# A transformer block in three stages: the head of a stage is computed inside the stage ahead of it

**Profile.** The page is one execution under the profiler, slowest core; times in us unless marked ns, Lnnn a source line. Parts: engine busy times, 40 slices in busy tenths (PEclk is TensorE's granted clock), DMA queues, the critical chain, the costliest instruction groups (busy, mean ns, idle before and its releaser), DMA issues.

```text
span 1402.9 us, 21978 instructions
## 1 busy us (share of the span) xinstructions
PE 1307.5 (93%) x7914; PEld 1108.9 (79%) x7914; DVE 1023.7 (73%) x1387; ACT 749.9 (53%) x932; POOL 323.5 (23%) x206
## 2 busy tenths in 40 slices
PE   5899999997699999987899899999999999999997
PEld 4789999997578888775578778888888888888885
DVE  5567666774435665634499749999999999999994
ACT  3555555553234343412221338777777777777772
POOL 0244433331012212101232101222222222222212
PEclk9899999999699999988899999999999999999999
DMA  7233233220201100101620159999999999999971
GB/s 239 74 96 91 88 89 88 89 85 1 53 30 31 60 30 30 60 0 54 267 72 29 38 199 420 413 398 361 384 361 384 363 378 364 368 380 370 374 277 33
DMA packets 79693, 263.79 MB, mean 188 GB/s; under 512 B 6888, under 2 KB 43144, under 8 KB 54920
## 3 DMA queue, kind: packets, MB, share of 16 engines
q1 hardware_dynamic: 76072, 254.90, 49.0%
q0 software_dynamic: 3584, 8.39, 2.6%
HBM read 254.68 MB, written 8.59 MB: 188 GB/s over the span
## 4 chain that ended last, share of the span: by engine, by line
PE 44%; issue 4%; DVE 3%; DMA 1%; ACT 1%; DVEq 0%; SPq 0%; POOLq 0%; ACTq 0%; POOL 0%
PE ps L43 14%; PE ps L45 14%; PE ps L44 14%; PE ps L1342 2%; DVE c_best_at L1562 1%; DMA c_slots<-in_wu 1%; PE ps L1327 0%; DVE c_score L1568 0%; PE ps L1291 0%; DVE c_hs L1553 0%; DMA c_s_raw<-in_su 0%; DVE c_slots_lo L1613 0%; DVE c_xn L1517 0%; ACT all_xth L1430 0%; DVE c_hsl L1580 0%
## 5 line engine op out<-in xcount | busy, mean ns | idle before, releaser
L1613 DVE TENSOR_TENSOR c_slots_lo<-c_slots,c_weh 128x2048 fp32r<-128x2048 f32 x128 | 287.6, 2286 | 10.8 <-ACT c_weh L1464 10.8
L1464 ACT ACTIVATE c_weh<-c_slots 128x2048 fp32r<-128x2048 f32 x128 | 238.0, 1907 | 2.7 <-DMA c_slots<-in_wg 1.6
L43 PE MATMUL ps<-c_weh,c_xgtl 128*128 128x512 f32 x512 | 205.4, 401 | 0.0
L45 PE MATMUL ps<-c_weh,c_xgth 128*128 128x512 f32 x512 | 199.9, 390 | 0.0
L44 PE MATMUL ps<-c_slots_lo,c_xgth 128*128 128x512 f32 x512 | 199.4, 390 | 0.0
L1464 ACT ACTIVATE c_wdh<-c_slots 128x2048 fp32r<-128x2048 f32 x64 | 122.9, 1920 | 135.1 <-PE ps L45 135.1
L1613 DVE TENSOR_TENSOR c_slots_lo<-c_slots,c_wdh 128x2048 fp32r<-128x2048 f32 x64 | 146.2, 2284 | 0.0
L45 PEld LDWEIGHTS ps<-c_weh,c_xgth 128*128 128x128 f32 x512 | 96.1, 188 | 21.0
L44 PEld LDWEIGHTS ps<-c_slots_lo,c_xgth 128*128 128x128 f32 x512 | 96.4, 188 | 18.3
L43 PEld LDWEIGHTS ps<-c_weh,c_xgtl 128*128 128x128 f32 x512 | 96.3, 188 | 17.9
L1708 POOL TENSOR_TENSOR c_pool_stand<-ident 128x1 f32<-128x1 f32 x16 | 31.8, 1986 | 335.8 <-DVE c_eo L1623 335.8
(11 more groups left out here) (258 smaller groups left out, 3506.5 us busy)
## 6 DMA issues: line engine op xcount, KB each, us to landing
c_slots<-in_wg SPq DMA_DIRECT2D x64, 1024.0 KB, 7.1
c_slots<-in_wu SPq DMA_DIRECT2D x64, 1024.0 KB, 7.5
c_slots<-in_wd SPq DMA_DIRECT2D x64, 1024.0 KB, 7.0
ctxT_raw<-in_ctxT SPq DMA_DIRECT2D x32, 385.5 KB, 3.3
ctx_raw<-in_ctx SPq DMA_DIRECT2D x32, 384.0 KB, 3.2
b_wqk_raw<-in_attn_wq SPq DMA_DIRECT2D x10, 256.0 KB, 3.0
b_wqk_raw<-in_attn_wk SPq DMA_DIRECT2D x10, 256.0 KB, 3.4
b_wv_raw<-in_attn_wv SPq DMA_DIRECT2D x9, 256.0 KB, 4.2
```

The lines of the kernel that those rows point to most:

```text
L43: pe.matmul(out, wl, xh, start=start, stop=False)
L45: return pe.matmul(out, wh, xh, start=False, stop=stop)
L1464: act.activation(hi, slots[n][:, a], ACT.Copy).then_inc(we_hi[a], 1)
L1613: dve.tensor_tensor(slots_lo[n][:, a], slots[n][:, a], hi.bitcast(F32), ALU.subtract).then_inc(we_lo[a], 1)
```

**Timings so far.**

- median of 3 runs: 1408.93 us (1404.24 to 1409.94)
- the profiled execution, its own time: 1404.68 us
- its span: 1402.9 us
- TensorE matmul busy: 1307.5 us (93%), 7914 instructions
- VectorE busy: 1023.7 us (73%)
- ScalarE busy: 749.9 us (53%)
- GpSimd busy: 323.5 us (23%)
- mean granted TensorE clock: 0.962
- mean DMA rate: 188 GB/s

**Reference program.**

```python
x = x + xattn(_layernorm(x), ctx_768, mask, W_q, W_k, W_v, W_o, b_o)   # 8 heads of 64, 257 context rows of 384 per sequence
x = x + attn(_layernorm(x), wq, wk, wv, wo, rel_bias)                  # 16 heads of 64, bias by relative position
x = x + ffn(_layernorm(x), gate_w, Wg, Wu, Wd, Sg, Su, Sd)             # shared expert (1024) and 16 experts (2048)

# attn
scores = einsum('bhqd,bhkd->bhqk', q, k) + compute_bias(rel_bias, s, s)
out = einsum('bhqk,bhkd->bhqd', softmax(scores), v).reshape(b, s, 1024) @ wo
# ffn
scores = softmax(flat_x @ gate_w.T).T
topk_weight, topk_idx = top_k(scores, 128)          # each expert takes its 128 best tokens
h = gelu(xg @ Wg.T) * (xg @ Wu.T); eo = (h @ Wd.T) * topk_weight
out = scatter_add(eo) + (gelu(x @ Sg.T) * (x @ Su.T)) @ Sd.T
```

**Change tried.** The last group of stage A now also computes stage B's head for token groups 0 to 6, stage B's bias and the split of its first query and key weights. The output projection of stage B computes stage C's head for token groups 0 to 6, writes these normalised tokens to memory, and splits the gate and the first shared weights. Group 7 alone is normalised and transposed in the new stage, between products that use the other groups. In stage B the high and low parts of the first seven head pairs for the first projected group are made within the last pair, so that 21 of its 24 matmuls need no result of that pair. The bias product has 32 output rows, copied four times, where it had 128. In stage A some splits on ScalarE and VectorE swap places in every group (`split_probs` ahead of `split_ctx`, `normalise(3)` ahead of `split_absorbed`), and the order of the first loads changes. The buffers are laid out anew, and the loops of stage B's output projection are unrolled.

```diff
@@ stage A, TensorE @@
+                def bias_products(half):
+                    pe.wait_ge(rel_in, 32)
+                    pe.wait_ge(max_ready, B - 1)
+                    for j in range(half * S // 2, (half + 1) * S // 2):
+                        mm = pe.matmul(ps[0:S, 0, j * SH:(j + 1) * SH], nxt.onehot[:, j, :], nxt.rel[:, :], start=True, stop=True)
+                    mm.then_inc(bias_ps, 1)
+
+                def turn_next(g):
+                    pe.wait_ge(next_xn, g + 1)
+                    if g >= 2:
+                        pe.wait_ge(next_lo, g - 1)
+                    else:
+                        pe.wait_ge(max_ready, B)
+                    for k in range(KD):
+                        mm = pe.transpose(ps[:, 1 + g % 2 * 2, k * P:(k + 1) * P], nxt.xn[:, g % 2, k * P:(k + 1) * P], ident[:, :])
+                    mm.then_inc(next_ps, 1)
...
                     if not last:
                         absorb(g + 1, 0)
+                    else:
+                        bias_products(0)
                     attend(g, 1)
...
                     turn_probs(g, 3)
                     if not last:
                         scores(g + 1, 0)
+                    else:
+                        turn_next(0)
+                        turn_next(1)
                     attend(g, 3)
                     if not last:
                         scores(g + 1, 1)
+                    else:
+                        turn_next(2)
+                        turn_next(3)
                     values(g)
                     if not last:
                         scores(g + 1, 2)
+                    else:
+                        for n in range(4, G - 1):
+                            turn_next(n)
@@ stage A, ScalarE @@
                     split_out(g, 1)
+                    split_probs(g, 2)
                     split_ctx(g, 3)
-                    split_probs(g, 2)
...
+                    else:
+                        act.wait_ge(bias_ps, 2)
+                        for n in range(BPG):
+                            act.activation(nxt.bias[n * S:(n + 1) * S, :, :].rearrange("p h j -> p j h"), ps[0:S, 0, :].rearrange("p (j h) -> p j h", h=SH), ACT.Copy).then_inc(bias_turned, 1)
                     split_out(g, 2)
+                    split_probs(g, 3)
                     if not last:
                         split_ctx(g, 4)
-                    split_probs(g, 3)
...
@@ stage B, TensorE @@
-                steps(pe, G // 2, step)
-
-                pe.wait_ge(rel_in, 32)
-                for j in range(S):
-                    mm = pe.matmul(ps[:, 7, j * SH:(j + 1) * SH], onehot[:, j * P:(j + 1) * P], rel[:, :], start=True, stop=True)
-                mm.then_inc(bias_ps, 1)
-                pe.wait_ge(wqk_lo, 1)
-                pe.wait_ge(bias_ready, 1)
-                for half in range(2):
-                    pe.wait_ge(xt_lo, 4 * half + 4)
-                    projected(0, 0, half)
-                    projected(0, 1, half)
+                projected(0, 0, 0)
+                projected(0, 1, 0)
+                pe.wait_ge(xn_ready, 1)
+                for k in range(KD):
+                    mm = pe.transpose(ps[:, 0, k * P:(k + 1) * P], xn[:, 1, k * P:(k + 1) * P], ident[:, :])
+                mm.then_inc(xt_ps, 1)
+                pe.wait_ge(xt_lo, 1)
+                projected(0, 0, 1)
+                projected(0, 1, 1)
...
+                pe.wait_ge(part_lo, 1)
+                project(0, range(NP - 1))
+                pe.wait_ge(fin_lo, 1)
+                project(0, [NP - 1]).then_inc(proj_ps, 1)
+                for g in range(1, G):
+                    pe.wait_ge(fin_lo, g + 1)
+                    if g >= 2:
+                        pe.wait_ge(x_done, g - 1)
+                    project(g, range(NP)).then_inc(proj_ps, 1)
+                    if g >= 2:
+                        turn_next(g - 2)
+                turn_next(G - 2)
@@ stage B, VectorE, output projection @@
+                for g in range(G):
                     dve.wait_ge(proj_ps, g + 1)
+                    dve.tensor_tensor(x[:, g, :], x[:, g, :], ps[:, g % 2, :], ALU.add).then_inc(x_done, 1)
+                    if g + 2 < G:
+                        split_heads(g + 2, slice(0, NP))
+                    if g < G - 1:
+                        dve.wait_ge(x_done, g + 1)
+                        dve.bn_stats(stats[:, g, :], x[:, g, :]).then_inc(next_bn, 1)
+                        dve.wait_ge(next_bn, g + 1)
+                        dve.bn_aggr(mv[:, g, :], stats[:, g, :]).then_inc(next_mv, 1)
+                        dve.wait_ge(next_mv, g + 1)
+                        dve.tensor_scalar(rstd[:, g:g + 1], mv[:, g, 1:2], EPS, None, ALU.add).then_inc(next_var, 1)
+                    if g:
+                        center_next(g - 1)
+                    if g >= 2:
+                        split_next(g - 2)
+                split_next(G - 2)
@@ stage C, TensorE @@
-                steps(pe, G // 2, step)
-                pe.wait_ge(gate_lo, 1)
-                pe.wait_ge(xt_lo, G)
-                for half in range(2):
+                def logits(half):
                     at = slice(half * 512, (half + 1) * 512)
                     for k in range(KD):
                         mm = products(pe, ps[0:E, 4 + half, :], (gateh[:, k, :], gatel[:, k, :]), (xth[:, k, at], xtl[:, k, at]), k == 0, k == KD - 1)
+                    return mm
+
+                logits(0)
+                pe.wait_ge(xn_ready, 1)
+                for k in range(KD):
+                    mm = pe.transpose(ps[:, 6, k * P:(k + 1) * P], xn[:, 1, k * P:(k + 1) * P], ident[:, :])
+                mm.then_inc(xt_ps, 1)
+                hidden(0, 0, [0])
+                pe.wait_ge(xt_lo, 1)
+                mm = logits(1)
                 mm.then_inc(logit_ps, 1)
...
-                hidden(0, 0)
+                hidden(0, 0, [1])
```

More of the change, by code:

```diff
@@ L462, in group @@
                     exponentials(g, 3)
+                    if last:
+                        act.wait_ge(next_var, 1)
+                        act.activation(nxt.rstd[:, 0:G - 1], nxt.rstd[:, 0:G - 1], ACT.Sqrt).then_inc(next_std, 1)
                     if not last:
@@ L486, in group @@
                         act.activation(aoh[s * DH:(s + 1) * DH, :, :], ps[0:DH, 4 if s else 7, :].rearrange("p (m n) -> p m n", m=XP), ACT.Copy).then_inc(ao_hi, 1)
+                    if last:
+                        for n in range(4, G - 1):
+                            split_next(n)
                 def roots(half):
@@ L638, in group @@
                     masked_max(g, 3)
-                    if not first:
+                    if last:
                         measure(g - 1)
+                        dve.wait_ge(measured, G - 1)
+                        for n in range(G - 1):
+                            dve.bn_aggr(nxt.mv[:, n, :], stats[:, n, :]).then_inc(next_mv, 1)
+                        dve.wait_ge(next_mv, G - 1)
+                        dve.tensor_scalar(nxt.rstd[:, 0:G - 1], nxt.mv[:, 0:G - 1, 1], EPS, None, ALU.add).then_inc(next_var, 1)
+                    normalise(g, 3)
                     if not last:
                         split_absorbed(g + 1, 0)
-                    normalise(g, 3)
                     split_out(g, 1)
@@ L648, in group @@
                         split_absorbed(g + 1, 2)
+                    if last:
+                        dve.wait_ge(next_std, 1)
+                        dve.reciprocal(nxt.rstd[:, 0:G - 1], nxt.rstd[:, 0:G - 1]).then_inc(next_rstd, 1)
+                        dve.wait_ge(next_rstd, 1)
+                        center_next(0)
+                        center_next(1)
                     split_out(g, 2)
                     split_probs(g, 3)
+                    if last:
+                        split_next(0)
+                        center_next(2)
+                        split_next(1)
+                        center_next(3)
                     if not last:
@@ L657, in group @@
                     split_out(g, 3)
-                    if not last:
+                    if last:
+                        for n in (2, 3):
+                            split_next(n)
+                            center_next(n + 2)
+                    else:
                         masked_max(g, 5)
+                        if not first:
+                            measure(g - 1)
                         normalise(g, 5)
@@ L936, in copy_values, with pair @@
                     act.activation(vt[:, half * 512:(half + 1) * 512], ps[:, 4 + half, :], ACT.Copy).then_inc(vt_ready, 1)
-                def pair(p, last):
+                def pair(p, last, more):
                     copy_values(p, 0)
@@ L942, in pair @@
                     copy_values(p, 1)
+                    if last:
+                        act.wait_ge(ao_even, NP - 1)
+                        act.wait_ge(ao_odd, NP - 1)
+                        act.wait_ge(k_ps, 2 * NP)
```

(121 more changed lines are left out.)

396 lines of the change are left out of this document (213 added, 183 removed).

**Predicted.** The prediction took TensorE (93% busy) to bound the kernel except in the heads of stages B and C. Gains of 16 (head of B), 14 (head of C), 0 (projection) and 1 (splits) made 31 us: 1378 from 1408.93, range 1365 to 1393.

**Effect.** The kernel now needs 3.6% less time.

The changed kernel takes 1356.12 us (median of 4 runs, 1353.0 to 1364.24) against 1407.34 us for the kernel before (4 runs, 1404.24 to 1409.94): a ratio of 0.9642, with a 95% interval from 0.9615 to 0.967, so about 51 us less.

What follows compares the result with a forecast made beforehand.

Steps and rivals of the forecast that it cites:

- the swapped splits: Stage A, reordered splits in each group: may give 1 to 3 us over eight groups, entered in the sum as 1.
- the start of stage B's products: Head of stage B: its first 48 products begin only near 380 us, after a stage start at about 358.6.
- the projection of stage B: Stage B's output projection: a shorter wait at its start and added transposes cancel, net nothing.
- The head of stage B: Start of stage B: 21 us less waiting, about 5 given back, a gain of about 16 us.
- The 5 us set against the gain: Given back at stage B's head: stage A's last group has more to do, and early products partly meet the half clock.
- 3.75 less 1: Start of stage B's projection: 3.75 us of wait before the first matmul vanish, about 1 us goes to the added split.
- Little of the half clock is left there: Start of stage B's projection: little time at half clock remains there; no size given.
- the 28 transposes: Stage B's projection: 28 transposes enter a TensorE that is full there, costing some 4 us.
- The head of stage C: Start of stage C, up to the first choice of tokens: a gain of about 17 us, less 3 for stage B's longer end.
- What is won ahead of the experts stays won: Experts in stage C: bound by TensorE, so time gained ahead of them is kept.
- The way to the other side: Stage A's last group and the projections: in-order TensorE stalls on each normalised group, 32 us lost, about 1410 us; slower 0.03.

**Why the prediction was wrong.**

The time was forecast as 1378 us, in a range of 1365 to 1393; it is 1356.12. The direction was right, and the heads of the two stages are the larger part of the gain, as forecast. But the gain was forecast as 31 us and is 51 by the medians (47.4 between the profiled spans), and the steps that failed are the swapped splits, counted as 1 us, the start of stage B's products, read as 380 us, and the projection of stage B, put at nothing. The main cause of the measured gain is the two stage heads, which left TensorE waiting or at half clock and now run inside the stages ahead: putting stage B's head back alone costs 19.6 us (1375.7 against 1356.1), putting stage C's layernorm, transposes and order of products back alone costs 14.4 us (1370.5). A reorder inside stage A gives 6.4 us more in the traces (8.0 between the medians of the kernel before with and without it). The projection of stage B starts its sums 6.8 us sooner, which was read from the two traces; no run has that part of the change alone.

**The swapped splits of stage A, "1 to 3 us over eight groups", 1 in the sum.** This is the largest miss, 5.4 us. With the swaps alone the kernel before took 1400.3 us instead of 1408.3, and reached the seventh sum of stage A 6.4 us earlier (315.2 against 321.6 us). Of these some 1.5 us are one group that ran at a lower clock before. The page before had the price in one row: 21.4 us idle before the first matmul of the probabilities, 16.6 of them ended by VectorE's `p`, the last rows of the split probabilities. On ScalarE a split of the next context stood ahead of the split that `p` waits for. With the swaps alone that wait is 8.9 us. The run moves the splits of ScalarE and of VectorE together, so the share of each is not shown. The forecast did not set these lines of the change against their row.

**The head of stage B, "a gain of about 16".** Measured: the head is 24.6 us shorter, the last group of stage A 2.8 us longer and the first pair 2.3 us longer, which leaves 19.4; the changed kernel with this head put back takes 19.6 us more. The step that failed is "its first 48 products begin only near 380", read from a window that begins there. They began at 389.3 us. Between 374.3 and 388 us TensorE did the bias product, 13.8 us at half clock, which was never looked up. So the products now begin 31 us sooner after the last sum of stage A (2.0 us behind it instead of 33.2), not 21. Part of that is given back within the head: from its first product to the scores it takes 24.0 us instead of 17.3, with two waits of 1.4 to 1.6 us for group 7 and a clock of 0.80 to 0.88. The 5 us set against the gain for the fuller last group and a half clock met early were about right (2.8 + 2.3), and part of the 2.8 is chance: with only the head of stage C put back, and stage A the same, the last group was 1.1 us longer than before, at a mean clock of 0.95 and not 0.91.

The bias product is not only hidden now, it is smaller: with 32 instead of 128 output rows and nothing else changed the kernel before took 1400.1 us (0.9935), and the product 3.6 us instead of 13.8 at the same clock. In the changed kernel its first 32 of 64 instructions take 1.2 us at full clock. The stationary operand here is the one-hot table, 32 partitions by 128 columns before and 32 by 32 after, and each step is mostly its load: the weight loads are busy for 13.7 of the 13.8 us and for 3.5 of the 3.6. 13.83 us over 64 is 216 ns, 3.59 over 64 is 56 ns. The Trainium skill, "TensorE: Matmul & The Clock Gate", section "LDWEIGHTS (loading the stationary operand)", says that such a load takes time by the number of columns and not by the rows of the contraction. By that rule a quarter of the columns takes a quarter of the time; the traces agree, with a ratio of 3.9.

**The projection of stage B, "net nothing".** Measured: 4.6 us shorter, with 0.7 us more in the last pair. The two terms were both mis-sized. The first sum of the projection came 12.4 us after the last pair's result before (601.5 to 613.9) and 5.6 us after it now: 6.8 us, where 3.75 less 1 had been counted. The windows fit that: before, the projection began with 11 matmuls in 5 us at a clock of 0.50; now 21 matmuls fill the wait, and the clock is at 0.98. "Little of the half clock is left there" was itself in the text, with no number in the sum. On the other side the 28 transposes cost 2.2 us, not 4: with them the groups stand 6.0 us apart, without them 5.6, and the projection is 46.9 us long instead of 44.7.

**The head of stage C, "about 17, less 3".** Measured: 15.4 us, with the longer end of stage B already inside, where 14 were counted. This was the best of the terms. What was not foreseen are 2.6 us in the sixteen choices behind it: they are 83.1 us long before, 80.5 with the head moved and 83.4 with it put back.

**"What is won ahead of the experts stays won."** It held: from the last choice to the end the traces differ by 0.2 us.

**Not in the forecast:** the first sum of stage A comes 1.8 us sooner (106.6 against 108.3 us), of which the swaps alone give 0.2. A wait of 4.0 us in the first group, for the load of the last context rows, is gone there: in the changed kernel this load no longer stands behind a wait for the last queries. No run has the new order of the loads alone.

Also not in the forecast: six pairs of heads in stage B are 0.3 us longer each (25.7 against 25.4), 1.8 us in all. It is there in all three kernels with the new layout and the new stage B, and in neither of those made from the kernel before (25.4). It is spread over the products that read the normalised tokens: such a block of 24 matmuls takes 5.4 to 5.6 us before, and some 0.1 us more after. Whether the new places of the buffers or the new order of the loads does it was not tried.

**The way to the other side**, a TensorE that stalls on each normalised group, did not come about: in the projection a group takes 6.0 us, 0.4 us more than without the transposes.

In the sum of the profiled spans: 31 forecast, + 5.4 (swaps), + 1.6 (start of stage A), + 3.4 (head of B), + 3.9 (projection with the last pair), + 1.4 (head of C), + 2.6 (choices), - 1.8 (pairs), - 0.2 (rest) = 47.3, against 47.4 measured. The medians differ by 51.2 us; the profiled execution of before was some 3 us below its median and that of after 1 us above.

**What to carry to other kernels.**

A stage's head is worth more than the engines' work in it: measure it from the last result of the stage ahead to the first product of the new one, name what TensorE does in each part of it, and take its durations at the clock that was granted there. Set every reordered line of a diff, however small, against the row of the waits that it touches, and multiply by its count: over the groups of stage A a few swapped splits gave 6 to 8 us. The bias product, with 16 moving columns, was paid by its stationary operand: three more copies of 1.0 us replaced 10.2 us of TensorE. Compare one group or pair across several traces before its time is put down to the change, as the same code ran 1.5 us longer in some groups.

**What the runs showed of the hardware.**

At the half clock 64 matmul instructions with a 32 x 128 stationary operand in float32 and 16 moving columns took 13.83 us, with a 32 x 32 operand 3.59 us. The 128 rows cost 10.2 us more on TensorE than the 32, and saved three copies of 1.0 us on ScalarE.

After idle stretches the granted clock was 0.50 from 360 to 390 us before; in the changed kernel products that start 2 us after the last sum of the stage ahead met a mean clock of 0.83 between 350 and 360 us. It still fell later: 0.50 between 375 and 380 us, behind 3.59 busy us of 5 between 370 and 375. The first pair, which runs there, is the one that became 2.3 us longer; with stage B's head put back it took 25.7 us, as the other pairs. In stage A one group before took 36.8 us at a mean clock of 0.95, where the groups around it took 35.3 us at 1.00.
